# Graph layer: node stage in 200-node tiles from the transposed table, and address loads issued ahead of node work

### What is the reference?

```python
h = relu((x - mean(x)) / sqrt(var(x) + 1e-5))            # 12,500 nodes x 64
out = concat([h[src], edge_attr]) @ W1a + b1a            # 400,000 edges, sorted by dst
out = selu(out) @ W1b + b1b
mean = segment_sum(out, dst) / max(counts, 1)
y = selu(concat([h, mean, u[0]]) @ W2a + b2a) @ W2b + b2b
return x + y
```

### What does the change do?

`normed` in memory is gone. The node stage works on 100 columns of `pairs` (200 nodes) in every even chunk, with block-diagonal 128x128 weights and biases as matmuls of one row; the sums are read straight from `acc`, the first tile has 100 nodes, and one tile is left after the last chunk. Address loads take up to 24 addresses, cut into even parts, where they took up to 32 and a rest. On VectorE the load of a turn's first part is issued ahead of the half-masks and of the node work of that turn; on ScalarE the wait for the masks stands behind the load.

```diff
-            found = []
-            for e in wanted:
-                if found and found[-1][0] + found[-1][1] == e and found[-1][1] < 32:
-                    found[-1][1] += 1
-                else:
-                    found.append([e, 1])
-            return found
+            n = len(wanted) // 4
+            parts = -(-len(wanted) // PART)          # PART = 24
+            sizes = [4 * (n // parts + (j < n % parts)) for j in range(parts)]
+            return [(wanted[0] + sum(sizes[:j]), sizes[j]) for j in range(parts)]
...
                 sp.wait_ge(h_ok, k + 1)
-                for a, b in PARTS:
-                    sp.dma_start(h_v[a:b, cols], x_sb[a:b, cols]).then_inc(h_out, 16)
...
             # ScalarE, fill
-                    if c >= RAW:
-                        act.wait_ge(cols_ok, c - 1)
...
+                    if c >= RAW and q == 0 and e0 == ACT_COLS[plan][0]:
+                        act.wait_ge(cols_ok, c - 1)
                     for e, value in zip(range(e0, e0 + n), listed):
...
             # VectorE
+            def turn(c, par, q):
+                parts = parts_of(c, q)
+                for j, (e0, n) in enumerate(parts):
+                    listed = addresses(1 - par, e0, n)
+                    if j == 0:
+                        node_part(c, par, q)
+                    elif j == 1 and c >= RAW and par == 0 and q == 1:
+                        node_mean(c // 2 - 1, nd, loop_self, node_rows(c // 2 - 1)[1])
+                    copy_columns(c, 1 - par, q, e0, listed, ends=j == len(parts) - 1)
+                if c >= RAW and par == 0 and q == 1:
+                    node_first(c // 2 - 1, nd, loop_self, node_rows(c // 2 - 1)[1])
+
+            def node_part(c, par, q):
+                if q == 0:
+                    choose_halves(c, par)
+                if par == 0:
+                    k = c // 2 - 1
+                    if q == 1:
+                        node_counts(k, nd, loop_self, rows)
+                    elif q == 3:
+                        node_s(k, nd, rows)
+                    elif q == 4:
+                        free_output(k)
+                        node_out(k, k % 2, nd, rows)
...
             # TensorE
+            def node_linear(k, w, rows, held, sums, summed):
+                pe.wait_ge(w.o, k + 1)
+                mm(y_ps(rows), held, W_h[:, :], start=True, stop=False)
+                mm(y_ps(rows), ones[:, 0:rows], b_h[:, :], start=False, stop=True)
+                pe.wait_ge(*summed)
+                for b in range(2):
+                    last = mm(mean_of(rows)[:, b, :], sums[:, :, b], W_mean[:, :], start=True, stop=True)
+                last.then_inc(w.yz, 1)
...
             def chunk(c, par, loads):
                 edge_group(c, par, loads, 0)
-                node_hT(m, par, nd, hx_in[par], loads - 1)
                 edge_group(c, par, loads, 1)
-                node_first(m, nd)
+                if par == 0:
+                    node_first(k, c * CG)
                 edge_group(c, par, loads, 2)
                 edge_group(c, par, loads, 3)
-                node_vT(m, nd)
+                if par == 0:
+                    node_vT(k, nd, rows)
                 edge_group(c, par, loads, 4)
-                node_out(m, nd)
+                if par == 0:
+                    node_out(k, nd, rows)
```

More of the change, by code:

```diff
@@ L82, with node_rows @@
 M = NODES // CHUNKS
+PAIR_ROWS = 100
+FIRST_ROWS = 50
+NODE_TILES = 63
+TAIL = NODE_TILES - 1
 ROW_Q, ROW_T = LEFT_TILES[0][0]
-assert M * CHUNKS == NODES and M <= 128
+assert M * CHUNKS == NODES and 2 * (FIRST_ROWS + TAIL * PAIR_ROWS) == NODES and 2 * FIRST_ROWS == M
+def node_rows(k):
+    if k == 0:
+        return 0, FIRST_ROWS
+    return FIRST_ROWS + (k - 1) * PAIR_ROWS, PAIR_ROWS
 def build(nc, x, src_t, src_left, dst_t, dst_first, edge_t, u0, W1a, b1a, W1bT, b1b, W2a, b2a, W2b, b2b, out):
@@ L137, in build @@
         W_edge = sb("W_edge", [D + 1, D])
-        W_h = sb("W_h", [D + 1, D])
+        W_h = sb("W_h", [128, 128])
+        b_h = sb("b_h", [1, 128])
+        b2a_s = sb("b2a_s", [1, D])
         W_mean = sb("W_mean", [D + 1, D + 1])
-        W_out = sb("W_out", [D + 1, D])
+        W_out = sb("W_out", [128, 128])
+        b_out = sb("b_out", [1, 128])
+        b2b_s = sb("b2b_s", [1, D])
         W2m = sb("W2m", [D, D])
         W2g = sb("W2g", [D, D])
-        W2b_s = sb("W2b_s", [D, D])
+        W2b_s = sb("W2b_s", [128, D])
         W1bT_s = sb("W1bT_s", [D, D])
@@ L146, in build @@
         L_mean = sb("L_mean", [D, D + 1])
-        L_u0 = sb("L_u0", [D, D + 1])
-        L_one = sb("L_one", [D, D + 1])
+        L_u0 = sb("L_u0", [D, 1])
+        ones = sb("ones", [1, PAIR_ROWS])
         rs = sb("rs", [D, 1])
[L150 to L157, removed]
+        rc = sb("rc", [PAIR_ROWS, 2, 2])
+        nvT = sb("nvT", [128, PAIR_ROWS])
+        node_room = sq[0:PAIR_ROWS, 1, :, :].rearrange("p t d -> p (t d)")
+        xn = node_room[:, 0:4 * D].rearrange("p (b d) -> p b d", b=2)
+        o_st = node_room[:, 4 * D:8 * D].rearrange("p (b d) -> p b d", b=2)
+        y = node_room[:, 8 * D:10 * D]
+        y_exp = node_room[:, 10 * D:12 * D]
+        again_h = raw[:, :, :].rearrange("p t d -> p (t d)")[:, 0:FIRST_ROWS]
+        again_tot = raw[:, :, :].rearrange("p t d -> p (t d)")[0:D + 1, FIRST_ROWS:FIRST_ROWS + M]
         hot_wide = ea[1][:, 0:WIDE]
@@ L201, in base_ps, with y_ps, mean_of, y_relu_ps @@
             return ps[:, 4 if g0 == 0 else 6, 0:g1 - g0]
-        y_ps = ps[0:M, 4, NODE_Y:NODE_Y + D]
-        agg_mean_ps = ps[0:M, 4, NODE_Y + D:NODE_Y + 2 * D]
-        count_ps = ps[0:M, 4, NODE_Y + 2 * D:NODE_Y + 2 * D + 1]
+        def y_ps(rows):
+            return ps[0:rows, 4, NODE_Y:NODE_Y + 2 * D]
+        def mean_of(rows):
+            return ps[0:rows, 4, NODE_Y + 2 * D:NODE_Y + 2 * D + 2 * (D + 1)].rearrange("r (b d) -> r b d", b=2)
+        def y_relu_ps(rows):
+            return ps[0:rows, 4, PAIR_ROWS:PAIR_ROWS + 2 * D]
+        vT_ps = ps[:, 4, 0:PAIR_ROWS]
         o_ps = y_ps
-        y_relu_ps = ps[0:M, 4, NODE_Y + 3 * D:NODE_Y + 4 * D]
         x_in = [sem(f"x_in{k}") for k in range(LCHUNKS)]
@@ L298, in build @@
         node_step = sem("node_step")
-        hx_in = [sem(f"hx_in{b}") for b in range(2)]
+        xn_in = [sem(f"xn_in{b}") for b in range(2)]
         o_out = [sem(f"o_out{b}") for b in range(2)]
         again_go = sem("again_go")
-        again_hx = sem("again_hx")
+        again_xn = sem("again_xn")
         again_out = sem("again_out")
@@ L306, in build @@
         P_v = P_dram.rearrange("(p t) d -> p (t d)", t=NT)
-        h_v = h_dram.rearrange("(p t) d -> p (t d)", t=NT)
-        N_W = 13 * 16
+        x_two = x.rearrange("(r two) d -> r (two d)", two=2)
+        out_two = out.rearrange("(r two) d -> r (two d)", two=2)
+        N_W = 15 * 16
         PARTS = ((0, SPLIT), (SPLIT, NP))
@@ L344, in build @@
         CLEARS = 6
+        LN_UNITS = first_unit[LCHUNKS]
         def pair_cols(k, t0, nt):
@@ L376, in load_edges, with load_nodes, store_nodes @@
                              ).then_inc(ea_in[par], 16)
[L378 to L383, removed]
+            def load_nodes(k):
+                r0, n = node_rows(k)
+                sp.dma_start(xn[0:n, k % 2, :], x_two[r0:r0 + n, :]).then_inc(xn_in[k % 2], 16)
+            def store_nodes(k):
+                r0, n = node_rows(k)
+                sp.dma_start(out_two[r0:r0 + n, :], o_st[0:n, k % 2, :]).then_inc(o_out[k % 2], 16)
             def load_lists(c, par):
@@ L445, in step @@
                 load_edges(c, par)
[L446 to L449, removed]
+                if par == 0:
+                    k = c // 2 - 1
+                    if k >= 1:
+                        sp.wait_ge(nd.o, k + 1)
+                        store_nodes(k - 1)
+                    load_nodes(k)
                 if c + 1 < CHUNKS:
@@ L473, in _ @@
                 step(c)
[L474 to L477, removed]
+            load_nodes(TAIL)
+            sp.wait_ge(nd.o, TAIL + 1)
+            store_nodes(TAIL - 1)
             sp.wait_ge(flag_ok, 1)
@@ L659, in exp_relu, with node_exp, node_vT @@
                     fill(c, 1 - par, q)
[L661 to L676, removed]
-            def chunk(c, par, fills=True):
[L679 to L683, removed]
+            def node_exp(k, w, rows):
+                act.wait_ge(w.y1, k + 1)
+                nc.scalar.activation(y_exp[0:rows, :], y[0:rows, :], ACT.Exp, bias=ln_alpha[0:rows, :])
+                nc.scalar.activation(y_relu_ps(rows), y[0:rows, :], ACT.Relu).then_inc(w.er, 1)
+            def node_vT(k, w, rows):
+                act.wait_ge(w.vT_ps, k + 1)
+                nc.scalar.copy(nvT[:, 0:rows], vT_ps[:, 0:rows]).then_inc(w.vT, 1)
+            def chunk(c, par, fills=True):
+                k = c // 2 - 1
+                rows = node_rows(k)[1]
+                exp_relu(c, par, 0, fills=fills)
                 exp_relu(c, par, 1, fills=fills)
```

(216 more changed lines are left out.)

71 lines of the change are left out of this document (21 added, 50 removed).

### Where does the old version spend its time?

One profiled execution on the slowest core, in us unless ns is written; L12 is line 12 of the kernel. 1 busy time (PEld: TensorE's weight loads), 2 busy tenths in 40 slices (PEclk: granted clock), 3 DMA queues, 4 the chain that ended last, 5 costly groups with the idle time before them and its releaser, 6 DMA issues.

```text
span 3443.9 us, 102491 instructions
## 1 busy us (share of the span) xinstructions
PE 2511.6 (73%) x14551; PEld 2419.1 (70%) x14551; DVE 2497.1 (73%) x26979; ACT 2865.0 (83%) x25084; POOL 2563.8 (74%) x2724
## 2 busy tenths in 40 slices
PE   4777777777777777777777777777777777777776
PEld 4777777776767767777767776767777777777776
DVE  6677777777777777777777777777777777777775
ACT  5788888888888888888888888888888888888885
POOL 6777777777777777777777777777777777777774
PEclk8555555555555555555555555555555555555555
DMA  7333333333333333333333333333333333333331
GB/s 191 64 67 70 77 68 67 67 76 71 67 67 68 76 70 67 67 67 74 74 67 68 67 73 74 67 67 67 77 70 67 68 67 76 72 67 67 69 78 31
DMA packets 193038, 247.57 MB, mean 72 GB/s; under 512 B 122402, under 2 KB 138644, under 8 KB 184228
## 3 DMA queue, kind: packets, MB, share of 16 engines
q1 hardware_dynamic: 104916, 150.76, 20.0%
q0 software_dynamic: 86912, 89.17, 12.4%
q10 hardware_dynamic: 528, 1.08, 0.1%
HBM read 230.44 MB, written 10.32 MB: 70 GB/s over the span
## 4 chain that ended last, share of the span: by engine, by line
DVE 35%; ACT 29%; issue 13%; PE 11%; DVEq 8%; ACTq 3%; DMA 1%; SPq 0%
ACT ps L649 23%; DVE ps L886 22%; DVEq L878 8%; PE ps L1121 5%; DVE Z L931 4%; DVE S L937 4%; PE ps L1107 3%; ACTq L644 3%; ACT E L656 3%; ACT ps L657 2%; DVE acc L905 1%; PE ps L1128 1%; DVE hot L920 1%; DVE cols L898 1%; DVE y L956 1%
## 5 line engine op out<-in xcount | busy, mean ns | idle before, releaser
L500 POOL DMA_INDIRECT G<-message_table,idx x2666 | 2515.3, 943 | 828.3 <-issue 785.1
L649 ACT COPY ps<-pairs 128x1 f32 x23224 | 2197.3, 152 | 463.4 <-issue 456.6
L886 DVE TENSOR_REDUCE ps<-pairs 128x1 f32 x23224 | 1498.7, 152 | 841.2 <-issue 839.4
L1121 PE MATMUL ps<-W_edge,ea 65*128 65x64 f32 x6250 | 1450.3, 419 | 0.9 <-DVE flag L998 0.5
L1107 PE MATMUL ps<-hot,S 128*65 128x32 f32 x6250 | 798.4, 295 | 868.0 <-DVE acc L905 827.5
L1107 PEld LDWEIGHTS ps<-hot,S 128*65 128x65 f32 x6250 | 734.3, 227 | 953.8 <-DVE S L937 936.8
L1121 PEld LDWEIGHTS ps<-W_edge,ea 65*128 65x128 f32 x6250 | 1402.4, 332 | 1.2 <-issue 0.6
L656 ACT ACTIVATE E<-Z,ln_alpha 128x320 f32<-128x320 f32 x625 | 348.8, 558 | 60.5 <-DVE Z L931 59.8
L931 DVE TENSOR_TENSOR Z<-G,ps 128x320 f32<-128x320 f32 x615 | 292.7, 476 | 19.9 <-PE ps L1128 17.5
L937 DVE SCALAR_TENSOR_TENSOR S<-E,ps 128x320 f32<-128x320 f32 x625 | 298.5, 478 | 9.1 <-ACT ps L657 9.1
L657 ACT ACTIVATE ps<-Z 128x320 f32<-128x320 f32 x625 | 261.2, 418 | 0.0
(11 more groups left out here) (109 smaller groups left out, 787.9 us busy)
## 6 DMA issues: line engine op xcount, KB each, us to landing
ea<-edge_t SPq DMA_DIRECT2D x125, 800.0 KB
G<-message_table SPq DMA_DIRECT2D x5904, 0.2 KB
G<-message_table,idx POOLq DMA_INDIRECT x2666
x_sb<-half_of SPq DMA_DIRECT2D x166, 84.0 KB
x_sb<-half_of SPq DMA_DIRECT2D x80, 116.0 KB
hx<-normed SPq DMA_DIRECT2D x125, 25.0 KB
hx<-x SPq DMA_DIRECT2D x125, 25.0 KB
out<-o_st SPq DMA_DIRECT2D x123, 25.0 KB
```

Source lines behind the costliest of these rows:

```text
L500: pool.indirect_dma_start(dst_rows, None, table, bass.IndirectOffsetOnAxis(idx[part][:, tile:tile + 1], 0)).then_inc(signal, 16)
L649: last = nc.scalar.copy(act_ps[:, k:k + 1], pairs[:, held_at(value, PAIRS_AT, NODES // 2)])
L886: last = nc.vector.tensor_reduce(out=dve_ps[par][:, k:k + 1], in_=pairs[:, held_at(value, PAIRS_AT, NODES // 2)], op=ALU.add, axis=AX.X)
L1121: last = mm(z_ps(slot)[:, t * D:(t + 1) * D], ea[par][0:D + 1, e0:e0 + TILE], W_edge[:, :], start=True, stop=not (offloaded and (q, t) in ...
```

### How long did it take before?

| quantity | value |
|---|---|
| time, median of 3 runs | 3445.43 us (3444.69 to 3448.49) |
| profiled execution, its own time | 3445.73 us |
| profiled execution, its span | 3443.9 us |
| busy PE, DVE, ACT, POOL | 2511.6, 2497.1, 2865.0, 2563.8 us |
| last addition to a window of `acc` begins | 3429.74 us |
| output additions of the last two node tiles begin | 3435.39 and 3440.73 us |

### What did the forecast say?

GpSimd's gather stream was taken as the floor: it runs from 69 to 3401, then about 3 us landing, 15.1 less 5.3, and 2.9 for the store. Span about 3416.7, time 3419 us, range 3408 to 3436.

### Did it help?

Run time stayed within half a per cent, down by 0.42%.

The changed kernel takes 3432.2 us (3431.05 to 3433.0, five runs), the kernel before beside it 3446.82 us: a ratio of 0.9958, 95% interval 0.9943 to 0.9972. The profiled execution has a span of 3430.2 us, 13.7 us less than before.

A forecast was written before the change was run, and what follows sets the result against it.

The forecast's parts named there:

- The gather stream is a floor that the change does not touch: GpSimd's message gathers never stop from 75.92 us to the last issue at 3407.92, 3,332 us, which the change leaves alone.
- VectorE and ScalarE save 1 to 2 us a chunk, VectorE catches up with the gathers and waits for rows: Chunk loop: 1 to 2 us off about 26.9 a chunk, mostly not cashed; VectorE, 18 us behind the last gather, catches up.
- the sentence on the other side: Strongest way to slower (chance 0.09): more VectorE loads and waits for TensorE's node products lengthen chunks by 0.2 us, about 3460 us.
- The start comes 7 us earlier without the store of normalised rows: Before the first message gather: 3.2 MB leave the transfer queues, GpSimd's 10.6 us wait shrinks by about 7, stream starts at 69.
- One node tile less at the end gives 5.3 us: Tail: last sum to last output addition, 15.1 us before, loses one node tile of 5.3 us as only one remains.
- Sum: Whole kernel: start, stream and tail add to a span of about 3416.7 us, 3419 us as time.

### Why the time fell by 15 us and not by 27

The main cause: the address loads bring the gain, and the node stage takes most of it back, because VectorE asks for TensorE's node products before they can be there. These waits stand ahead of the column copies: 2.9 us in group 1 and 2.15 us in group 4 of an even chunk, some 310 us in all, where the kernel before waited 6. With three of the 21 or 22 gathers of a chunk left out, so that the gathers cannot pace the kernel (one run each), the address loads alone take 3337.7 us, 109 less than the kernel before; the whole change takes 3432.3. As placed, then, the new node stage takes 95 of the 109 us back. With its steps in groups 1 and 4 moved behind the column copies the kernel takes 3277.2 us, 60 less than with the address loads alone.

At the full number of gathers most of this is invisible, because the gather stream stands close by: loads alone 3432.8, whole change 3432.2, node steps behind the copies 3426.6. That the first two agree is chance: with the loads alone VectorE reaches the gathers (its last sum is 4.7 us behind the last gather) and has the old end of 18.0 us before it, while in the whole change it stays 8.6 us behind and the end is 14.0 us.

Point by point:

- *The gather stream is a floor that the change does not touch.* Right: 3332.5 us from first to last gather, 3332.0 before, each with one early stop of just under 5 us. With the node steps behind the copies VectorE reached that floor, waited 166.5 us for gathered rows, and the kernel still took 3426.6 us; its last sum came 2.7 us behind the last gather, where the forecast had put about 3 without a row that shows it.
- *VectorE and ScalarE save 1 to 2 us a chunk, VectorE catches up with the gathers and waits for rows.* This is the step that failed. The pace fell by 0.08 us a chunk, 10 us in all, and the last sum came 8.6 us behind the last gather, not 3. Thinning out the gathers left the time at 3432.3 us, so the changed kernel never reached the floor. The estimate took the loads' gain and left out what comes instead: a wait put behind a load is hidden only as long as the load lasts, about 1 us here (an estimate: 16 addresses at 62 ns, from the waits in the last section), and the products came 2 to 3 us after VectorE asked. The prediction had named this wait, but only in the sentence on the other side, where loads and waits together cost 0.2 us a chunk. With fewer gathers, the address loads alone save 0.9 us a chunk, and the change with the node steps behind the copies 1.35: the 1 to 2 us were there, in another order.
- *The start comes 7 us earlier without the store of normalised rows.* Missed: the first message gather moved from 75.92 to 75.14. What the trace shows in place of the store: SyncE is held until 35.87 us by its store of the half-masks (36.10 before), ScalarE still waits 8.55 us for the first part of the message table to land (9.62 before), and SyncE issues at 71.17 us (71.95 before) the load of addresses for which the first message gather waits, behind the last part of that table. That these set the start is argued; no run took them away. The changed kernel's start:

```profile
21.54 14.29 SPq L447 DMA_DIRECT2D half_of<-E  x1
35.87 35.25 SPq L452 DMA_DIRECT2D message_table<-G  x10
...
49.60 0.37 ACT L601 COPY G<-ps 125x256 f32<-125x256 f32 x1 [8.55 <-DMA message_table<-G]
...
71.17 1.71 SPq L382 DMA_DIRECT2D idx<-src_t  x2
```

- *One node tile less at the end gives 5.3 us.* About right, 4.0 us: from the last sum to the end it took 14.0 us, 18.0 before. The last tile is slower: VectorE waits 2.38 us for the products before the last addition, where it waited 1.55.
- *Sum.* The forecast took 27.2 us off the span: 7 at the start, 14.9 from VectorE's catching up with the gathers, 5.3 at the end. The runs gave 0.8 at the start, 9.4 from the catching up and 4.0 at the end, less 0.5 for a slightly longer stream: 13.7 us. The time of 3432.2 us lies inside the range of 3408 to 3436 because the range was wide: half of the forecast gain did not come, and that the time lies inside all the same is luck.

### What carries over to other kernels?

Work put behind a load hides the load only if its own inputs are already there; a step that waits for another engine blocks everything queued behind it, and belongs where the result is due, not where a gap was seen. When two engines run at nearly the same pace, follow the distance between them along the run. In the kernel before, VectorE's last sum of a chunk followed the chunk's last gather by 52 us in chunk 2 and by 18 in the last chunk. So VectorE had never caught up with the gathers, and a faster loop could win only what was left of that distance. To price one side, take work off the other until it cannot be waited for.

### What did the runs show of the hardware?

The wait for an address load goes with the number of addresses. Second loads of a turn on VectorE in the changed kernel:

```profile
2004.10 1.55 DVE L895 TENSOR_REDUCE ps<-pairs 128x1 f32 x24 [0.95 <-issue]
...
2009.87 1.31 DVE L895 TENSOR_REDUCE ps<-pairs 128x1 f32 x20 [0.70 <-issue]
...
2020.98 1.07 DVE L895 TENSOR_REDUCE ps<-pairs 128x1 f32 x16 [0.45 <-issue]
```

That is about 62 ns an address ((0.95 - 0.45) / 8), and the line through them reaches zero near nine addresses, 0.55 us, or some nine copies of 61 ns ((1.55 - 0.15) / 23). These are the shortest waits of each size: over the whole run the second loads of 16 waited 0.56 us on the mean, and what lengthens them is not shown. It looks as if copies already queued cover the first part of the next load; that is argued, not shown. The Trainium skill ("Advanced Engine Details and Errata", section "Engine Queue Depths") gives VectorE and ScalarE on this chip a queue of 8, which fits these numbers.

A bias as a product of one row was not cheap: 474 ns on the mean, against 468 for the 128-row product beside it, with a granted clock of 0.50 (1.2 GHz) in that stretch; the pair of bias products of group 1 held TensorE for 0.68 us, the pair before it for 0.66. The Trainium skill ("TensorE: Matmul & The Clock Gate", section "Step-by-step: what each phase is for") says that throughput is purely a matter of the number of columns fed in. The trace agrees in that 128 columns took the same time over one row and over 128. In the critical order of group 1 the bias is 0.7 of the 2.9 us for which VectorE stood still.
